# A transformer block with routed experts: first normalization's statistics, load order, spare products and padding are rearranged

**Profile.** One profiled execution on the slowest core, in us unless ns is written; L12 is line 12 of the kernel. 1 busy time (PEld: TensorE's weight loads), 2 busy tenths in 40 slices (PEclk: granted clock), 3 DMA queues, 4 the chain that ended last, 5 costly groups with the idle time before them and its releaser, 6 DMA issues.

```text
span 284.7 us, 8312 instructions
## 1 busy us (share of the span) xinstructions
PE 214.8 (75%) x2113; PEld 188.8 (66%) x2114; DVE 230.8 (81%) x991; ACT 169.8 (60%) x489; POOL 173.2 (61%) x169
## 2 busy tenths in 40 slices
PE   0869875988888888954106999999999999999500
PEld 0557664866666677742004889989899898999400
DVE  3348999899999999997891987878878787888573
ACT  3216764566666667664802767777777677777530
POOL 6001165677777777778720278777777777777730
PEclk9979999799999999985555999999999999999965
DMA  7999101111111111111364244644434343427968
GB/s 209 302 347 301 32 20 40 41 38 38 38 38 38 38 39 39 49 38 49 108 125 73 51 104 102 105 104 104 104 84 103 85 103 85 92 59 237 342 179 250
DMA packets 49830, 30.87 MB, mean 108 GB/s; under 512 B 35370, under 2 KB 42931, under 8 KB 49811
## 3 DMA queue, kind: packets, MB, share of 16 engines
q1 hardware_dynamic: 40608, 18.94, 26.8%
q0 software_dynamic: 4544, 9.48, 11.1%
q10 hardware_dynamic: 4658, 2.23, 2.8%
HBM read 11.90 MB, written 13.61 MB: 90 GB/s over the span
## 4 chain that ended last, share of the span: by engine, by line
issue 33%; DVE 27%; POOL 20%; DMA 8%; PE 7%; ACT 3%; POOLq 1%; DVEq 1%; SPq 0%; ACTq 0%
POOL ybuf L1342 16%; DVE st L665 3%; DVE rope_a L726 3%; DMA slots<-rows,slot 3%; DVE nmax L741 2%; DVE rope_b L726 2%; POOL slots L1311 2%; DVE x_sb L756 2%; DMA wf<-ybuf 2%; DVE topi L797 1%; DVE rows L766 1%; POOL rstd L1298 1%; DVE mv L675 1%; DVE qkT L735 1%; DMA ybuf<-ys,dest 1%
## 5 line engine op out<-in xcount | busy, mean ns | idle before, releaser
L1342 POOL DMA_INDIRECT ybuf<-ys,dest x78 | 86.8, 1113 | 42.4 <-issue 24.5
L1243 ACT ACTIVATE hid<-bank,b1c 128x256 f32<-128x256 f32 x156 | 61.0, 475 | 40.0 <-PE bank L629 38.4
L1311 POOL DMA_INDIRECT slots<-rows,slot x64 | 64.3, 1004 | 25.5 <-issue 19.2
L647 PE MATMUL bank<-whl,hhl 128*128 x312 | 57.9, 220 | 0.0
L648 PE MATMUL bank<-whl,hhl 128*128 x312 | 57.6, 219 | 0.0
L646 PE MATMUL bank<-whl,hhl 128*128 x312 | 57.5, 220 | 0.0
L627 PE MATMUL bank<-xtT,whl 128*128 128x256 f16 x156 | 43.7, 280 | 14.5 <-DMA xtT<-slots 13.0
L1065 DVE SCALAR_TENSOR_TENSOR hhl<-hid,hhl 128x1024 f16<-128x1024 f32 x39 | 47.8, 1225 | 1.3
L628 PE MATMUL bank<-xtT,whl 128*128 128x256 f16 x156 | 43.6, 280 | 0.0
L629 PE MATMUL bank<-xtT,whl 128*128 128x256 f16 x156 | 43.6, 279 | 0.0
L1063 DVE TENSOR_SCALAR hhl<-hid 128x1024 f16<-128x1024 f32 x39 | 27.2, 696 | 19.7 <-ACT hid L1243 18.4
(11 more groups left out here) (144 smaller groups left out, 499.1 us busy)
## 6 DMA issues: line engine op xcount, KB each, us to landing
wf<-w SPq DMA_DIRECT2D x1, 2048.0 KB, 9.6
wf<-ybuf SPq DMA_DIRECT2D x4, 512.0 KB, 6.4
wf<-ybuf SPq DMA_DIRECT2D x8, 256.0 KB, 4.9
out<-x_sb ACTq DMA_DIRECT2D x8, 256.0 KB, 2.9
ybuf<-ys,dest POOLq DMA_INDIRECT x78, 2.5
slots<-padt SPq DMA_DIRECT2D x8, 133.0 KB, 3.7
slots<-rows,slot POOLq DMA_INDIRECT x64
slots<-padt SPq DMA_DIRECT2D x1, 931.0 KB, 6.6
```

The lines of the kernel that those rows point to most:

```text
L647: nc.tensor.matmul(ps, hh, lo, start=False, stop=False)
L1243: op = nc.scalar.activation(hid[:, c % 2, k, :], ps_h[c % 2][k], ACT.Gelu, bias=b1c[:, bass.ds(e, 1), k], scale=1.0 / (XS * WS))
L1311: nc.gpsimd.indirect_dma_start(slots, bass.IndirectOffsetOnAxis(slot[:, par, a, k:k + 1], 0), rows[:, par, a, :], None).then_inc(scat[par] ...
L1342: nc.gpsimd.indirect_dma_start(ybuf, bass.IndirectOffsetOnAxis(dest[:, c % EU, a:a + 1], 0), ys[:, c % 3, a, :], None).then_inc(st_y[c % E ...
```

**Old kernel.**

| | before |
|---|---|
| median of 3 runs | 285.51 us (285.1 to 288.22) |
| profiled execution, own time | 286.67 us |
| its span | 284.7 us |
| PE busy | 214.8 us (75%) |
| DVE busy | 230.8 us (81%) |
| ACT busy | 169.8 us (60%) |
| POOL busy | 173.2 us (61%) |
| scatters to `slots` (L1311), 64 on POOL | 64.3 us busy, 1004 ns each, 19.2 us of issue ahead of them |
| reciprocal deviations (L1298), 19 on POOL | 18.0 us busy, 949 ns each (four columns in most) |
| one of them with two columns | 0.74 us |

**Computes.**

```python
x = x + attention(layernorm(x))        # B=16, T=256, C=128, one head
    # Q = rope(n @ Wq + bq); K = rope(n @ Wk + bk); V = n @ Wv + bv
    # A = Q K^T / sqrt(C), causal; out = softmax(A) V Wo + bo
n = layernorm(x)
w, ind = top_k(n @ Wr, 2); w = softmax(w)
for e in range(8):                     # H=512
    y = gelu(n @ W1[e] + b1[e]) @ W2[e] + b2[e]
    x += (weight of e, zero where it is not chosen) * y
```

**Patch.** The statistics of the first normalization are made in six groups of batches, four of them ahead of the steps and two in steps 0 and 1, with a power of their own on GpSimd. The rows `x` are loaded in four pieces instead of three, and the masks `cb` ahead of the last piece. The bias row is split ahead of step 0's other work. TensorE does 16 products ahead of the steps, and 24 after the last scatter is issued, whose results nobody reads. VectorE's last eight weight pieces wait for that scatter too. The padding goes to `pads` in DRAM first, and from there to `slots`, in 16 pieces a region.

```diff
-X_PIECES = {0: 2, 2: 4, 4: B}
+X_PIECES = {0: 2, 2: 4, 4: 8, 8: B}
+NORM_PIECES = ((0, 1), (1, 2), (2, 4), (4, 8), (8, 12), (12, B))
...
+        pads = nc.dram_tensor("pads", (E * TR, ROW), F32, kind="Internal").ap()
...
             load_x(2)
+            load_x(4)
             sp.dma_start(cf_sb[:, 0:CF_ID], cf[:, 0:CF_ID]).then_inc(ld_rope, 16)
-            load_x(4)
             sp.dma_start(cb_sb[:].bitcast(mybir.dt.uint16), cb).then_inc(ld_cb, 16)
+            load_x(8)
...
+            sp.dma_start(pads.rearrange("(n p a) w -> p n (a w)", p=P, a=RA),
+                         padt[:, 0:E].rearrange("p n a w -> p n (a w)")).then_inc(st_pads, 16)
+            sp.wait_ge(st_pads, 16)
...
-                sp.dma_start(slots[bass.ds(r, TR), :].rearrange("(p a) w -> p (a w)", a=RA),
-                             padt[:, e].rearrange("p a w -> p (a w)")).then_inc(st_tail, 16)
+                sp.dma_start(slots[bass.ds(r, TR), :].rearrange("(q a) w -> q (a w)", q=16),
+                             pads[e * TR:(e + 1) * TR, :].rearrange("(q a) w -> q (a w)", q=16)).then_inc(st_tail, 16)
...
+            pe.wait_ge(crow_ok, 1)
+            pe.wait_ge(b2_ok, 1)
+            for _ in range(16):
+                mm = nc.tensor.matmul(bank[4][:, :], crow_b[:, 0:P], b2_b[:, 0:4, :], start=True, stop=True)
+            mm.then_inc(warm_mm, 1)
+
             attention_steps(pe, step, 0, 3)
...
+            pe.wait_ge(scat_written, 1)
+            for _ in range(WARM):
+                mm = nc.tensor.matmul(bank[0][:, 0:TR], whl[:, 0, 0:P], whl[:, 0, 0:TR], start=True, stop=True)
+            mm.then_inc(warm_mm, 1)
+
             pe.wait_ge(tab, TAB_STEPS)
...
+            def ln1_variances(g):
+
+                lo, hi = (NT * q for q in NORM_PIECES[g])
+                if lo // NT in X_PIECES:
+                    dve.wait_ge(ld_x[lo // NT], 16)
+                for t in range(lo, hi):
+                    op = nc.vector.bn_stats(st1[:, t, :], x_sb[:, t, :])
+                op.then_inc(ln1_st, 1)
+                dve.wait_ge(ln1_st, g + 1)
+                for t in range(lo, hi):
+                    op = nc.vector.bn_aggr(mv1[:, t, :], st1[:, t, :])
+                op.then_inc(ln1_mv, 1)
+                dve.wait_ge(ln1_mv, g + 1)
+                nc.vector.tensor_scalar(ve1[:, lo:hi], mv1[:, lo:hi, 1], EPS, None, ALU.add).then_inc(ve1_ok, 1)
...
-                     (ln1_mean_var, 2), (rows_weight_difference, -3), (slot_rows, -3), (add_rope, 0),
-                     (ln1_stats, 3), (seen_before_next, -3)]
+                     (rows_weight_difference, -3), (slot_rows, -3), (add_rope, 0),
+                     (seen_before_next, -3)]
 
             def step(i, c):
+                if isinstance(i, int) and c == 0:
+                    split_crow()
...
                 if isinstance(i, int):
-                    if c == -2:
-                        spread_bv()
-                    if c == -1:
-                        start_rows()
                     if c == 0:
-                        split_crow()
+                        ln1_shifts(3)
+                        ln1_variances(4)
+                    if c == 1:
+                        ln1_shifts(4)
+                        ln1_variances(5)
+                    if c == 2:
+                        ln1_shifts(5)
...
-            attention_steps(dve, step, 3, 3)
+            ln1_variances(0)
+            spread_bv()
+            ln1_shifts(0)
+            ln1_variances(1)
+            start_rows()
+            ln1_variances(2)
+            ln1_shifts(1)
+            ln1_variances(3)
+            ln1_shifts(2)
+            attention_steps(dve, step, 0, 3)
...
-            for n in range(sum(map(len, WEIGHT_STEPS.values())), 2 * E):
+            dve.wait_ge(scat_written, 1)
+            for n in range(E, 2 * E):
                 weights_low(n)
...
+                last = isinstance(i, int) and (c, a, k) == (B - 1, NT - 1, TOPK - 1)
                 nc.gpsimd.indirect_dma_start(
                     slots, bass.IndirectOffsetOnAxis(slot[:, par, a, k:k + 1], 0),
-                    rows[:, par, a, :], None).then_inc(scat[par], 16)
+                    rows[:, par, a, :], None, **({"engine_sem": scat_written} if last else {})).then_inc(scat[par], 16)
...
-            attention_steps(pool, step, 1, 4)
+            for g in range(len(NORM_PIECES)):
+                ln1_deviations(g)
+            attention_steps(pool, step, 0, 4)
```

More of the change, by code:

```diff
@@ L107, in block_kernel @@
         b2_b = sb("b2_b", [P, E, C], BF16)
[L108 to L115, removed]
+        mhalf = sb("mhalf", [P, 4 * NT], F32)
+        vscale = sb("vscale", [P, NT], F32)
+        st1 = sb("st1", [P, B * NT, 6], F32)
+        mv1 = sb("mv1", [P, B * NT, 2], F32)
+        ve1 = sb("ve1", [P, B * NT], F32)
+        rstd1 = sb("rstd1", [P, B * NT], F32)
+        shift1 = sb("shift1", [P, B * NT], F32)
+        st = sb("st", [P, 2, NT, 6], F32)
+        mv = sb("mv", [P, 2, NT, 2], F32)
+        ve = sb("ve", [P, 2, NT], F32)
+        rstd = sb("rstd", [P, 2, NT], F32)
+        shift = sb("shift", [P, 2, NT], F32)
         xn = sb("xn", [P, 2, NT, C], F32)
@@ L230, in block_kernel @@
         st_tail = sem("st_tail")
+        st_pads = sem("st_pads")
         bvb_ok = sem("bvb_ok")
@@ L241, in block_kernel @@
         ln2_mv = sem("ln2_mv")
+        ve1_ok = sem("ve1_ok")
+        rstd1_ok = sem("rstd1_ok")
+        shift1_ok = sem("shift1_ok")
         ve_ok = sem("ve_ok")
@@ L287, in block_kernel @@
         res0 = sem("res0")
+        scat_written = sem("scat_written")
+        warm_mm = sem("warm_mm")
         cnt_mm = sem("cnt_mm")
@@ L315, in block_kernel @@
         AU = 2
-        AHEAD = 3
         def attention_steps(eng, step, lead, lag):
@@ L328, in attention_steps @@
                 step(0, c)
-        def norms(i, c):
-            return (0 if has(i, c + AHEAD, B) else NT), (2 * NT if has(i, c, B) else NT)
         EU = EXPERT_UNROLL
@@ L372, in block_kernel @@
         TAB_STEPS = 20
+        WARM = 24
         block = ctx.enter_context(nc.Block())
@@ L567, in positions @@
                 if isinstance(i, int) and c == 0:
-                    pe.wait_ge(cst_ok, 4)
+                    pe.wait_ge(cst_ok, 3)
                 pe.wait_ge(seen_ok, q + 1)
@@ L662, in _ @@
         def _(dve):
-            def stats(par, at, x, q, st_ok):
+            def ln1_variances(g):
[11 more added lines that the diff above has]
+                nc.vector.tensor_scalar(ve1[:, lo:hi], mv1[:, lo:hi, 1], EPS, None, ALU.add).then_inc(ve1_ok, 1)
@@ new lines, in ln1_shifts, with ln2_stats @@
+            def ln1_shifts(g):
+                lo, hi = (NT * q for q in NORM_PIECES[g])
+                dve.wait_ge(rstd1_ok, g + 1)
+                nc.vector.scalar_tensor_tensor(out=shift1[:, lo:hi], in0=mv1[:, lo:hi, 0], scalar=-1.0,
+                                               in1=rstd1[:, lo:hi], op0=ALU.mult, op1=ALU.mult).then_inc(shift1_ok, 1)
+            def ln2_stats(i, c):
+                q, par = AU * i + c, c % 2
+                this = held(dve, q + 1)
+                dve.wait_ge(cst_ok, 3)
+                dve.wait_ge(x1_ok, this)
@@ L664, in stats, with ln2_mean_var @@
                 for a in range(NT):
-                    op = nc.vector.bn_stats(st[:, par, at + a, :], x[:, bass.ds(NT * q + a, 1), :]
+                    op = nc.vector.bn_stats(st[:, par, a, :], x1_sb[:, bass.ds(NT * q + a, 1), :]
                                             .rearrange("p o c -> p (o c)"))
-                op.then_inc(st_ok, 1)
-            def mean_var(par, at, q, st_ok, mv_ok):
+                op.then_inc(ln2_st, 1)
+            def ln2_mean_var(i, c):
+                q, par = AU * i + c, c % 2
@@ L671, in mean_var @@
                 this = held(dve, q + 1)
-                dve.wait_ge(cst_ok, 4)
-                dve.wait_ge(st_ok, this)
+                dve.wait_ge(cst_ok, 3)
+                dve.wait_ge(ln2_st, this)
                 for a in range(NT):
[L675 to L695, removed]
+                    op = nc.vector.bn_aggr(mv[:, par, a, :], st[:, par, a, :])
@@ L697, in variances @@
+                op.then_inc(ln2_mv, 1)
             def variances(i, c):
                 q, par = AU * i + c, c % 2
[L700 to L707, removed]
+                dve.wait_ge(ln2_mv, q + 1)
@@ L709, in shifts @@
+                nc.vector.scalar_tensor_tensor(out=ve[:, par], in0=mv[:, par, :, 1], scalar=EPS,
+                                               in1=vscale[:], op0=ALU.add, op1=ALU.mult).then_inc(ve_ok, 1)
             def shifts(i, c):
                 q, par = AU * i + c, c % 2
[L712 to L715, removed]
+                dve.wait_ge(rstd_ok, q + 1)
@@ L717, in rope @@
+                nc.vector.scalar_tensor_tensor(out=shift[:, par], in0=mv[:, par, :, 0], scalar=-1.0,
+                                               in1=rstd[:, par], op0=ALU.mult, op1=ALU.mult).then_inc(shift_ok, 1)
             def rope(i, c, n):
```

(41 more changed lines are left out.)

**After the run.** The edit saved 3.1% of the run time.

The changed kernel took 277.5 us (median of 4, 276.49 to 278.61) against 285.96 us for the kernel before (4 runs on the same chip). The ratio is 0.9693, 95% interval 0.9623 to 0.9763: faster by about 3%.

A forecast was written before the change was run, and what follows sets the result against it. VectorE and GpSimd were taken to bind the attention steps together; steps 6.5, start 2.5, turn 2 and spare products 2 us sum to 13 of 285.5 us, about 272.5 us. Forecast 273.5 us, range 268.5 to 279.5 us.

The forecast's parts named there:

- its own sum: Whole kernel: 6.5 + 2.5 + 2 + 2 = 13 us off 285.5 us, about 272.5 us.
- the start: Before the steps: early masks, earlier bias split and faster clock bring the first row maximum forward, less moved statistics; 2.5 us.
- the turn: Turn to the experts: padding from DRAM in long pieces is out of the last scatter's way; 2 us.
- the spare products: Ahead of the experts: some 22 first products run at 0.21 instead of 0.11 us; spare products give 2 us back.
- the term for the steps: Attention steps: from 6.67 to 6.15 us each, a gain of 0.5 us over 13 steps, 6.5 us.
- The main cause: Attention steps: VectorE, binding together with GpSimd, loses 0.72 us of first-normalization statistics for each batch.
- the floor of 5.9 us for VectorE: Attention steps: VectorE's least time per step once the first normalization's statistics have left, about 5.9 us.
- GpSimd's share: Attention steps: GpSimd binds with VectorE; four scatters at 1.0 + 0.3 us and a 0.74 us power, about 6.0 us.
- the faster clock that the forecast counted on at the start: Start: a faster clock helps bring the first row maximum forward, within the start's 2.5 us.
- The feared stall of VectorE in step 0: Step 0: in-order VectorE stalls on the last half of the rows; with late copies about 289 us; slower 0.02.
- The other half of that fear: Turn: DRAM-to-DRAM copies land after the scatters and hold first expert loads; with the stall about 289 us; slower 0.02.

**Why the prediction was right, and where it missed.**

The time fell inside the range and on the forecast side, 277.5 us where 273.5 us was forecast (1 us above its own sum) and 268.5 to 279.5 us given. The gain was 8.5 us and not 12 us. The cause of the largest part was right; the terms for the start, the turn and the spare products were all too large, and the term for the steps came close by luck.

- **The main cause** of the faster kernel was named: VectorE bounds the attention steps (busy 29.58 of 30 us before), and the first normalization's statistics are work taken out of them. With that part of the change alone, and GpSimd's shorter power that comes with it, the steps took 6.34 us instead of 6.97 us, the very length that the whole change gives, and the stretch of eleven steps fell from 75.1 to 69.4 us, 5.7 of the 8.6 us between the two spans.
- **The gain of the steps, put at 0.5 us in each of 13 steps or 6.5 us, came out at 5.7 us, by errors that offset each other.** That closeness is luck. The step was put at 6.67 us, since nine rotations' worth of instructions fell into 60 us; the distance between two row maxima (VectorE's row maximum of the scores, one a batch, marks a step) is 6.97 us. So the floor of 5.9 us for VectorE was too low as well; the measured step is 6.34 us with VectorE busy 29.4 of 30 us. A step gained 0.63 us, but only eight of the eleven distances had something to lose: the kernel before makes the statistics three batches ahead, and its last three steps took 6.37, 6.25 and 6.19 us already. At 0.63 us each these eight give some 4.9 us. About 0.7 us more is of another kind: between the fifth and the sixth row maximum the kernel before needed 7.68 us, with TensorE's granted clock at 0.86 from 48 to 60 us, where the changed kernel has 1.00. Whether the change has a part in that isn't shown.
- **GpSimd's share was seen rightly in kind.** The forecast had the two engines bind closely together. With GpSimd's power put back to four columns a step took 6.43 us and GpSimd no longer waited for VectorE: so the full gain needed both the shorter work of VectorE and the shorter power. With the power over two columns, 0.32 us shorter, GpSimd's own floor would be about 6.1 us, an estimate, where the forecast had 6.0 us, and VectorE alone bounds the step of 6.34 us.
- **The start is the term that missed most: 2.5 us were forecast, 0.64 us measured.** Kernels that do the same work there had their fifth row maximum between 47.87 and 48.98 us, the kernel before at 48.51 us, so even the 0.64 us isn't clear of the spread. The first row maximum did come 2.3 us earlier (17.87 instead of 20.21 us), but the second came 8.76 us after it instead of 5.63 us. Two things ate the gain. VectorE makes two groups of statistics in steps 0 and 1, about 2.3 us each; with them left out, the fifth row maximum came 1.4 us earlier. And the second projection ran at 0.42 us a product instead of 0.24 us, since TensorE's clock had fallen: it stood idle from 10.7 to 13.2 us, while VectorE was with the statistics and the bias row. The first projection had taken 1.99 us instead of 3.78 us, but nobody waited for it: VectorE was not done until 13.0 us. Without the 16 spare products the first projection took 3.78 us again, but the clock stayed up for the second, which took 1.95 us instead of 3.39 us; the second row maximum came 1.96 us earlier and the fifth at 47.22 instead of 47.87 us. So the faster clock that the forecast counted on at the start gave nothing: the spare products only moved the slow stretch to where VectorE waited for TensorE.
- **Load order and the earlier bias split probably helped**, by what remains: with the statistics moved alone the fifth row maximum came at 50.51 us, with the whole change at 47.87 us, and the spare products aren't needed for that. No run shows either of the two by itself, and part of the 2.6 us may be the clock, granted 0.76 from 30 to 36 us with the statistics alone and 1.00 with the whole change.
- **The turn: 2 us were forecast for padding from DRAM, 0.4 us measured.** The forecast took the small packets for what held up the last scatter. From the scatter's start to the first expert load it is 5.42 us before and 5.07 us after, because the new copies end hardly earlier than the scatter did: SyncE issues one every 0.68 us and the last lands 3.25 us after its issue. With half of them issued by ScalarE's queue the wait was for the scatter again, and it was still 4.94 us. Where the padding came from and who issued it moved this distance by 0.5 us at most. What keeps the scatter's landing near 5 us stays open.
- **The spare products ahead of the experts: 2 us were forecast, 1.26 us measured, and that in a good case.** Before, the first 22 or so products run at 0.21 us; with the spare ones they run at 0.11 us from the first on, and VectorE splits the first hidden tile into its two f16 parts 3.23 us after the first product instead of 4.49 us without them. The products' own saving is larger, but the second tile's load comes later than the faster products would want it: TensorE waits 0.41 us for it. In two variants of the changed kernel that kept these 24 products (the late statistics left out, and GpSimd's power over four columns) TensorE stood idle 1.93 and 2.35 us between them and the first expert product, where it was 1.76 us in the changed kernel; there the clock fell back within about 1 us of that product, and the split came after 3.48 and 4.13 us. The spare products raise the clock, but the gap behind them can lose it again.
- Of the experts' 1.92 us the rest is not put down to the change: at the last tile's split only 0.66 us of the gain are left, and the stretch behind it is 1.26 us shorter than before, but among the kernels run here, which don't differ there, that stretch takes between 19.05 and 20.58 us, and the last tile's split comes between 111.73 and 113.3 us after the first product.
- The feared stall of VectorE in step 0 did not come: the last rows were there when it reached them at 15.4 us. The other half of that fear, copies that land later than the scatters and hold the first expert load, did come, but for about 0.1 us: with the copies issued earlier the load followed the scatter's start by 4.94 instead of 5.07 us.

On the clock, the Trainium skill, "TensorE: Matmul & The Clock Gate", section "What's actually happening", has two levels, with the lower one as the default that activity lifts. The traces agree: the granted clock is 0.50 or 1.00 of 2.4 GHz, with values between where a stretch holds both; it falls behind idle stretches of TensorE, such as the 2.48 us ahead of 13.2 us in the changed kernel, and the 24 spare products ahead of the experts lift it from 0.50 to 1.00 at about 143 us, 2 us before the first real one.

**What to carry to other kernels.**

Take a step's length from the distance of one instruction's starts, and look in the kernel before for steps that already lack the work you want to move: they give the gain without an experiment. Work moved into idle time ahead of a loop costs what the idle time doesn't hold, and TensorE, waiting for it, may lose its clock as well. Spare products pay only where the next real product is what everyone waits for, and only if no idle gap behind them loses the clock again: ahead of the experts they gave between 0.4 and 1.26 us, ahead of the steps nothing. Before a gain of about 1 us is put down to a part of a change, compare several kernels that do the same work in that stretch.

**What the runs showed of the hardware.**

- A small instruction can move the bound of a step: GpSimd's power over two columns takes 0.73 us, over four 1.05 us, over eight 1.64 us, and the 0.3 us between two and four columns is enough to move the bound of a step of 6.34 us from VectorE to GpSimd.
- A padding copy from DRAM to DRAM in 16 pieces keeps SyncE's queue for 0.50 us, and with the address registers 0.68 us from one to the next; the copies from SBUF before went out eight in 4.0 us, those from DRAM eight in 5.45 us. These copies' issue was slower, not faster; whether by their pieces or by their source in DRAM wasn't tried apart.
- The granted clock reads 1.00 ahead of the first recorded change, even where it can't be so: from 7 to 13 us in the kernel before, products of 256 columns took 0.47 us each under a granted clock of 1.00, and 0.24 us from 20 us on. Early in a span the products' own distance is the safer reading.
- A stretch at the lower clock falls in different places among kernels that do the same work there: between the first and fifth row maximum or behind it, with 0.7 to 1.2 us of delay each (2.6 us in one execution). That is as large as most parts of this change.
- The clock can fall behind a short gap: after 24 spare products that had raised it to 1.00, it held through gaps of 1.76 and 1.88 us in two kernels and was back at 0.50 within about 1 us of the first product behind gaps of 1.93 and 2.35 us in two others.
